# Spline features of a KAN layer: outer and inner cubes formed per pair of functions with GpSimd and PSUM operands

**Profile.** The page is one execution under the profiler, slowest core; times in us unless marked ns, Lnnn a source line. Parts: engine busy times, 40 slices in busy tenths (PEclk is TensorE's granted clock), DMA queues, the critical chain, the costliest instruction groups (busy, mean ns, idle before and its releaser), DMA issues.

```text
span 495.9 us, 4020 instructions
## 1 busy us (share of the span) xinstructions
PE 406.0 (82%) x1036; PEld 188.7 (38%) x1036; DVE 435.3 (88%) x548; ACT 374.1 (75%) x535; POOL 36.1 (7%) x46
## 2 busy tenths in 40 slices
PE   3999978497995699799999999955999945565574
PEld 2334544365581444344444444421444411221221
DVE  4999979653336899999999999999999999999996
ACT  1572355436357989998899989988998899989980
POOL 9100013022311200000000000000000000000000
PEclk9999999799788599999999999998899999988979
DMA  8500000000000000000000000000000000000000
GB/s 314 227 0 2 0 0 0 2 0 1 0 0 1 1 0 1 0 0 1 0 1 0 0 1 0 0 0 21 0 0 0 0 0 22 1 0 21 0 1 22
DMA packets 3200, 7.93 MB, mean 16 GB/s; under 512 B 368, under 2 KB 2672, under 8 KB 2928
## 3 DMA queue, kind: packets, MB, share of 16 engines
q1 hardware_dynamic: 2608, 7.08, 3.7%
q10 hardware_dynamic: 576, 0.66, 0.5%
HBM read 6.69 MB, written 1.05 MB: 16 GB/s over the span
## 4 chain that ended last, share of the span: by engine, by line
PE 47%; DVE 36%; ACT 7%; issue 6%; DVEq 2%; DMA 1%; SPq 0%; ACTq 0%
PE ps L957 13%; PE ps L985 12%; DVE arena L1268 10%; DVE arena L1266 10%; DVE arena L1283 6%; PE ps L754 5%; PE ps L736 3%; DVE arena L1285 3%; PE ps L865 2%; PE ps L884 2%; ACT x L613 2%; DVE arena L1260 2%; PE ps L765 2%; DMA x<-in_x 1%; PE ps L317 1%
## 5 line engine op out<-in xcount | busy, mean ns | idle before, releaser
L985 PE MATMUL ps<-arena,w 128*128 128x512 f32 (+1 forms) x288 | 138.3, 628 | 46.9 <-DVE arena L1283 35.3
L985 PEld LDWEIGHTS ps<-arena,w 128*128 128x128 f32 x288 | 54.4, 197 | 130.3 <-issue 91.3
L1268 DVE SCALAR_TENSOR_TENSOR arena<-arena,kn 128x1024 f32<-128x1024 f32 x80 | 103.2, 1290 | 0.0
L586 ACT ACTIVATE arena<-arena 128x1024 f32<-128x1024 f32 x80 | 83.9, 1049 | 25.4 <-DVE arena L1260 23.5
L957 PE MATMUL ps<-arena,w 128*128 (+1 forms) x216 | 96.8, 610 | 5.7 <-ACT arena L656 3.2
L1266 DVE TENSOR_TENSOR arena<-arena 128x1024 f32<-128x1024 f32 x80 | 97.6, 1220 | 0.0
L587 ACT ACTIVATE arena<-arena,kn 128x1024 f32<-128x1024 f32 x80 | 90.7, 1133 | 0.0
L613 ACT ACTIVATE x<-arena,neg_knots 128x512 f32 (+1 forms) x128 | 84.4, 707 | 0.0
L1283 DVE SCALAR_TENSOR_TENSOR arena<-arena 128x1024 f32 (+1 forms) x60 | 73.3, 1222 | 3.2 <-DVE arena L1268 2.9
L957 PEld LDWEIGHTS ps<-arena,w 128*128 128x128 f32 x216 | 42.0, 195 | 60.2 <-issue 56.2
L1260 DVE TENSOR_SCALAR arena<-x,kn 128x1024 f32<-128x1024 f32 x60 | 48.6, 809 | 2.2 <-ACT x L613 2.2
(11 more groups left out here) (169 smaller groups left out, 367.2 us busy)
## 6 DMA issues: line engine op xcount, KB each, us to landing
w<-in_w SPq DMA_DIRECT2D x2, 2304.0 KB, 13.4
x<-in_x SPq DMA_DIRECT2D x4, 256.0 KB, 5.5
out<-t SPq DMA_DIRECT2D x4, 256.0 KB, 2.2
arena<-in_wa ACTq DMA_DIRECT2D x1, 288.0 KB, 5.4
arena<-in_wb SPq DMA_DIRECT2D x1, 256.0 KB, 6.3
consts<-in_consts ACTq DMA_DIRECT2D x1, 192.0 KB, 4.0
arena<-in_consts ACTq DMA_DIRECT2D x1, 136.0 KB, 6.6
vecs<-in_vecs ACTq DMA_DIRECT2D x1, 28.0 KB, 5.7
```

The costliest lines, as they stand in the source:

```text
L586: nc.scalar.activation(outer[:, g], neg[:, g], ACT.Square).then_inc(s_uv, 1)
L985: ins = nc.tensor.matmul(out_bank(c), w2[:, m, k, :], operand(n0 + m, k), start=(m == 0 and k == 0), stop=(m == MT - 1 and k == SLOTS - 1))
L1268: nc.vector.scalar_tensor_tensor(inner[:, g], neg[:, g], kn[:, 0:1], inner[:, g], ALU.add if g < NG - 1 else ALU.subtract, ALU.mult)\
```

**Starting point.**

| what | value |
|---|---|
| median of 3 runs | 498.01 us (497.04 to 498.08) |
| profiled execution, its own time | 497.68 us |
| its span, first to last instruction | 495.9 us |
| mean granted TensorE clock | 0.941 |
| TensorE busy | 406.0 us (82%) |
| VectorE busy | 435.3 us (88%) |
| ScalarE busy | 374.1 us (75%) |
| GpSimd busy | 36.1 us (7%) |
| VectorE busy from 220 to 460 us | 237.6 of 240 us |
| ScalarE busy from 220 to 460 us | 220.0 of 240 us |

**Computes.**

```python
def b_splines(x, grid, k):            # k = 3, grid of 12 even knots, 8 functions
    x = x[..., None]
    bases = ((x >= grid[:-1]) & (x < grid[1:])).astype(x.dtype)
    for j in range(1, k + 1):
        left = (x - grid[:-(j + 1)]) / (grid[j:-1] - grid[:-(j + 1)])
        right = (grid[j + 1:] - x) / (grid[j + 1:] - grid[1:-j])
        bases = left * bases[..., :-1] + right * bases[..., 1:]
    return bases
def kan_layer(x, grid, w_base, w_spline):
    return silu(x) @ w_base.T + einsum('nig,oig->no', b_splines(x, grid, 3), w_spline)
...
t = t + kan_layer(kan_layer(_ln_t(t), grid, w1...), grid, w2...)
```

**Change tried.** The eight functions of a tile are split in two ways. For functions 0, 2, 4 and 6, ScalarE takes the distance, GpSimd clamps two distances in one 128x1024 operation, ScalarE squares them, and GpSimd multiplies to the outer cube; ScalarE writes the inner square to a PSUM bank, where VectorE turns it into the inner cube, then subtracts. For functions 1, 3, 5 and 7, GpSimd clamps the input itself to the support, ScalarE takes its distance into another PSUM bank and makes both squares from it, and VectorE makes both cubes and the difference. VectorE works in operations of 128x512 in place of 128x1024, and each has one tensor operand in PSUM and one in SBUF. TensorE waits for each function in place of each pair. One PSUM bank now takes the output sums of all chunks but the last, so the output tiles of a chunk wait for the sum before to be added; the loops of ScalarE and GpSimd are unrolled; and the order of the last layer-norm steps beside the first tiles is another.

```diff
         ring = take(RING, SLOTS, CH)
         h_sb = take(MT, CH)
-        neg = take(NG, GB, CH)
-        outer = take(NG, GB, CH)
-        inner = take(NG, GB, CH)
+        spline_space = used[0]
+        used[0] += 2 * CH
+
+        dist = take(GB, CH)
+        neg = take(2, GB, CH)
+        cube = take(2, GB, CH)
+        near = take(2, GB, CH)
+        outer = take(2, GB, CH)
+        inner = take(2, GB, CH)
+        late_xc = take(2, CH)
+        late_sq = take(2, CH)
+        assert used[0] <= late_end
...
+        P_BANK, S_BANK = 5, (7, 4)
 
         def hidden_features(m):
             return h_sb[:, bass.ds(m, 1), :].rearrange("p o n -> p (o n)")
 
-        def behind(what, n, g, lag):
-
-            if g >= lag:
-                what(n, g - lag)
+        def behind(what, n, h):
+
+            if h == 1:
+                what(n, 0)
             elif not isinstance(n, int) or n > 0:
-                what(n - 1, g + NG - lag)
+                what(n - 1, 1)
...
@@ -384,9 +409,38 @@
             scale_diag(3)
             ln_diag(pool, 1, 1)
 
+            def job(n, src):
+
+                for h in range(2):
+                    at = 2 * n + h
+                    pool.wait_ge(s_dist, GB * (at + 1))
+                    if not isinstance(n, int) or n > 0:
+
+                        pool.wait_ge(s_inner, GB * (at - 1))
+                        pool.wait_ge(s_peak, GB * (at - 1))
+                    nc.gpsimd.tensor_scalar(neg[:, h], dist, kn[:, 1:2], kn[:, 1:2], ALU.min, ALU.subtract).then_inc(s_neg, 1)
+                    for j in range(GB):
+                        knot = HALF * h + 2 * j + 3
+                        nc.gpsimd.tensor_scalar(near[:, h, j, :], src, high[:, knot:knot + 1], low[:, knot:knot + 1],
+                                                ALU.min, ALU.max).then_inc(s_near, 1)
+                    pool.wait_ge(s_nsq, at + 1)
+                    nc.gpsimd.tensor_tensor(cube[:, h], cube[:, h], neg[:, h], ALU.mult).then_inc(s_cube, 1)
+
+            def last_diags():
+                ln_diag(pool, 1, 2)
+                ln_diag(pool, 1, 3)
+
+            with pool.If(pool.value_load(uneven[0:1, 0:1], min_val=0, max_val=1) == 0):
+                job(0, chunk(xn, 0))
+                job(1, chunk(xn, 1))
+                last_diags()
+                for c in range(2, NC + 2):
+                    if 2 < c <= NC:
+                        job(hidden_tile(c - 1), chunk(xn, c - 1))
+                    for m in range(MT):
+                        job(output_tile(c - 2) + m, h_sb[:, m, :])
+            with pool.Else():
...
-            def ramp(n):
-
-                act.wait_ge(s_a3, NBAS * (n + 1))
-                if not isinstance(n, int) or n > 0:
-                    act.wait_ge(s_d5, 2 * NG * n)
-                nc.scalar.activation(neg[:, NG - 1], da[:, (NG - 1) % 2], ACT.Relu, bias=kn[:, 1:2], scale=-1.0)\
-                    .then_inc(s_ramp, 1)
-
-            def squares(n, g):
-
-                at = n * NG + g
-                if g < NG - 1:
-                    act.wait_ge(s_rp, (NG - 1) * n + g + 1)
-                    knot_bias = kn[:, 1:2]
+            def distances(n, h, src):
+
+                if later(n, h):
+                    act.wait_ge(s_neg, 2 * n + h)
+                for j in range(GB):
+                    knot = HALF * h + 2 * j + 2
+                    nc.scalar.activation(dist[:, j, :], src, ACT.Abs, bias=neg_knots[:, knot:knot + 1]).then_inc(s_dist, 1)
+
+            def outer_square(n, h):
+
+                act.wait_ge(s_neg, 2 * n + h + 1)
+                nc.scalar.activation(cube[:, h], neg[:, h], ACT.Square).then_inc(s_nsq, 1)
+
+            def function_pair(n, h, j):
+
+                at = 2 * n + h
+                if j == 0:
+                    if later(n, h):
+                        act.wait_ge(s_bas, HALF * at - 1)
+                    else:
+                        act.wait_ge(s_ln[1]["done"], 2)
+                        act.wait_ge(s_sv, NC)
                 else:
-                    act.wait_ge(s_ramp, n + 1)
-                    knot_bias = kn[:, 7:8]
-
-                if not isinstance(n, int) or n > 0:
-                    act.wait_ge(s_bas, at - NG + 1)
-                nc.scalar.activation(outer[:, g], neg[:, g], ACT.Square).then_inc(s_uv, 1)
-                nc.scalar.activation(inner[:, g], neg[:, g], ACT.Square, bias=knot_bias, scale=2.0).then_inc(s_uv, 1)
+                    act.wait_ge(s_bas, HALF * at + 1)
+                nc.scalar.activation(ps[:, P_BANK, :], neg[:, h, j, :], ACT.Square, bias=kn[:, 1:2], scale=2.0)\
+                    .then_inc(s_psq, 1)
+
+                knot = HALF * h + 2 * j + 3
+                act.wait_ge(s_near, GB * at + j + 1)
+                nc.scalar.activation(ps[:, S_BANK[j], :], near[:, h, j, :], ACT.Abs, bias=neg_knots[:, knot:knot + 1])\
+                    .then_inc(s_peak, 1)
+                act.wait_ge(s_peak, GB * at + j + 1)
+                nc.scalar.activation(outer[:, h, j, :], ps[:, S_BANK[j], :], ACT.Square, bias=kn[:, 7:8]).then_inc(s_ssq, 1)
+                nc.scalar.activation(inner[:, h, j, :], ps[:, S_BANK[j], :], ACT.Square, bias=kn[:, 7:8], scale=2.0)\
+                    .then_inc(s_ssq, 1)
 
             def ring_free(n):
...
+            def job(n, src, early=(), mid=(), end=()):
+
+                for h in range(2):
+                    if h == 1 and not (isinstance(n, int) and n == 0):
                         silu(n, src)
-
-                    for k in range(GB):
-                        knot = GB * g + k + 2
-                        nc.scalar.activation(da[:, g % 2, k, :], src, ACT.Abs, bias=neg_knots[:, knot:knot + 1])\
-                            .then_inc(s_a3, 1)
-                    for i, step in enumerate(beside.get(g, ())):
+                    distances(n, h, src)
+                    if h == 0:
+                        for step in early:
+                            step()
+                    behind(lambda n, h: function_pair(n, h, 0), n, h)
+                    outer_square(n, h)
+                    behind(lambda n, h: function_pair(n, h, 1), n, h)
+                    for step in (mid, end)[h]:
...
-                ln_var(pe, 1, c)
-            for c in range(2, NC):
-
-                pe.wait_ge(s_ln[1]["done"], c - 1)
-                ln_bcast(pe, 1, c)
...
@@ -977,8 +1035,12 @@
                 if isinstance(c, int) and c == 0:
 
                     pe.wait_ge(s_ln[1]["done"], NC)
-                if not isinstance(c, int) or c > 1:
-                    pe.wait_ge(s_o3, c - 1)
+                if isinstance(c, int) and c == NC - 1:
+
+                    pe.wait_ge(s_h3, MT * NC)
+                elif not isinstance(c, int) or c > 0:
+
+                    pe.wait_ge(s_o3, c)
                 for m in range(MT):
                     for k in range(SLOTS):
                         operands_ready(n0 + m, k)
...
             do.step(nc.vector.tensor_scalar(kn[:, 1:2], kn[:, 0:1], 2.0, None, ALU.mult))
-            do.step(nc.vector.tensor_scalar(kn[:, 7:8], kn[:, 0:1], -2.0, None, ALU.mult))
+            do.then(nc.vector.tensor_scalar(kn[:, 7:8], kn[:, 0:1], -2.0, None, ALU.mult))
+            grid = vecs[:, V_GRID:V_GRID + NKNOT]
+            do.step(nc.vector.tensor_scalar(low[:, :], grid, kn[:, 1:2], None, ALU.subtract))
...
-
-
-            def clamped(n, g):
-                dve.wait_ge(s_a3, GB * (n * NG + g + 1))
-                nc.vector.tensor_scalar(neg[:, g], da[:, g % 2], kn[:, 1:2], kn[:, 1:2], ALU.min, ALU.subtract).then_inc(s_rp, 1)
-
-            def cubes(n, g):
-
-                at = n * NG + g
-                dve.wait_ge(s_uv, 2 * at + 1)
-                nc.vector.tensor_tensor(outer[:, g], outer[:, g], neg[:, g], ALU.mult).then_inc(s_d5, 1)
-                dve.wait_ge(s_uv, 2 * at + 2)
-                nc.vector.scalar_tensor_tensor(inner[:, g], neg[:, g], kn[:, 0:1], inner[:, g],
-                                               ALU.add if g < NG - 1 else ALU.subtract, ALU.mult)\
-                    .then_inc(s_d5, 1)
-
-            def unused(n, j):
+                ln_inv(dve, 1, 2, 2)
+
+            def slot(n, k):
 
                 if not isinstance(n, int) or n >= RING:
-                    dve.wait_ge(s_used, (n - RING) * (NG + 1) + j + 1)
-
-            def splines(n, g):
-
-                dve.wait_ge(s_d5, 2 * (n * NG + g) + 2)
-                unused(n, g + 1)
-                o = ring[:, bass.ds(n % RING, 1), 1 + g * GB:1 + (g + 1) * GB, :].rearrange("p o k n -> p (o k) n")
-                if g < NG - 1:
-                    nc.vector.scalar_tensor_tensor(o, inner[:, g], 0.0, outer[:, g], ALU.min, ALU.subtract).then_inc(s_bas, 1)
-                else:
-                    nc.vector.scalar_tensor_tensor(o, inner[:, g], 0.0, outer[:, g], ALU.max, ALU.subtract, reverse1=True)\
-                        .then_inc(s_bas, 1)
-
-            def job(n, beside={}):
-
-                for g in range(NG):
```

(219 more changed lines are left out.)

66 lines of the change are left out of this document (26 added, 40 removed).

**Predicted.** VectorE bounds the spline stretch before, ScalarE after, at about 15.7 us per tile against about 16.3. 20 tiles x 0.6 us saves 12 us, start and end about even: 486 us from 498, range 472 to 508 us.

**Outcome.** Change in run time: +9.7%.

| what | before | after |
|---|---|---|
| median of the runs made together | 497.52 us | 545.99 us (544.16 to 546.35) |
| ratio, 95% interval | | 1.0967 [1.0937, 1.0997] |
| profiled execution: span | 495.9 us | 544.3 us |
| VectorE busy | 435.3 us | 393.0 us (72%) |
| ScalarE busy | 374.1 us | 380.7 us (70%) |

The change costs 48 us. The page of the kernel after shows where to look: from slice 16 on ScalarE and GpSimd have mostly sevens and eights, VectorE fives to eights, and no engine of the spline chain is busy all the time.

What follows compares the result with a forecast made beforehand.

Steps and rivals of the forecast that it cites:

- What bounds the kernel before: Spline stretch: VectorE has almost no idle time; a tile is about 16.3 us, twenty tiles some 326 of the 498 us.
- What a PSUM operand does to VectorE: VectorE's 128x512 operations: a PSUM operand shortens none; 752 ns with a scalar from SBUF, 686 without.
- VectorE's tile: Spline stretch after the change: 20 VectorE operations of 128x512 per tile, eight waiting for the one before, about 14 us.
- ScalarE at 15.7 us per tile: Spline stretch: ScalarE becomes the bound, 15.5 us of work per tile and some 0.2 for handoffs through one bank.
- GpSimd's terms: Per half tile: product 2.4 us, wide clamp 2.3, two narrow clamps 1.2 each; 7.1 us fits into 7.8.
- The form of the sum: Spline tiles: per-engine sums compared, GpSimd's 7.1 us against a half tile of 7.8, ScalarE bounding at about 15.7 per tile.
- Its strongest way to the other side: GpSimd a third longer beside busy VectorE: 9.4 us per half tile bounds, about 548 us; chance of slower overall 0.28.
- The start and the end: Kernel's two ends: filling the longer chain costs a few us, finer last steps give about as much back.

**Why the prediction was wrong.**

The forecast was 486 us; the kernel took 546. The main cause is one operation: GpSimd's clamp of 128x1024, which takes a minimum and subtracts, lasts 3.78 us and lies on a loop through ScalarE. With a maximum in place of the subtraction, which computes wrong values but keeps all else, it lasted 1.19 us and the whole kernel took 492.2 us, 54 us less than the change.

- **What bounds the kernel before: right.** The prediction put a tile at about 16.3 us of VectorE; outer cubes of successive groups start 4.19 us apart, 3.60 to 3.80 for the group without a clamp, and the mean over 18 tiles is 16.4 us.
- **What a PSUM operand does to VectorE: right; VectorE's tile: about 1 us too low.** The forecast took 752 ns and 686 ns from rows with such operands; they came out at 750 and 692. It put VectorE at 14 us per tile; with the short clamp a pair of functions takes 3.75 to 3.92 us in the loops, so 15.0 to 15.3 us, as a step that reads the result of the one before starts 0.24 us or more after its end there. In the unrolled first tiles the same step starts 0.03 to 0.11 us after it; what in the loops makes the difference was not tried. In the kernel after, it was hidden behind the loop through the clamp.
- **ScalarE at 15.7 us per tile: a little high.** With the short clamp, half tiles of 7.14 and 7.66 us make 14.8, and the copies add 0.3 in the mean. VectorE and ScalarE would have been almost level.
- **GpSimd's terms: the step that failed.** "A 128x1024 product 2.4 us, the wide clamp 2.3 and two narrow ones 1.2 each, 7.1 us against a half tile of 7.8. It fits." The product measured 2.35, the narrow clamps 0.76 each, the wide clamp 3.78. All three came from scaling: the clamps from an operation of 128x128 with other arithmetic (two multiplications, 373 ns), as if all operations with one tensor cost the same per column. Nor does the scaling come out of that row: in proportion to the columns it gives 3.0 and 1.5 us, which with the product is 8.4 us and more than the 7.8; the forecast took less and gave no reason. With the subtraction first and the minimum second it still took 3.70 us. The Trainium skill, GPSIMD Engine Reference, section 4.1, calls operations with one input "roughly line-rate", and section 3.1 gives 769 ns for 512 elements at best. This case's narrow clamp by minimum and maximum is close to that (763 ns for 128x512), but the wide one by minimum and maximum takes less than twice that time (1,192 ns for 128x1024), and the one with a subtraction is far slower (3,776 ns).
- **The form of the sum failed with it.** The prediction compared each engine's sum with the half tile. GpSimd's true sum, 3.78 + 1.50 + 2.35 = 7.6 us, still fits into 7.8, and GpSimd did idle 1.1 to 1.6 us per half tile. What bound was the chain distances, clamp, outer square, one pair of functions, next distances, 8.67 and 9.19 us in turn. ScalarE's steps in it are 4.9 or 5.4 us; during the clamp's 3.81 us ScalarE does its other pair of functions and then idles 1.42. With the 2.3 us that the forecast took for the clamp, the same chain is 7.2 or 7.7 us (an estimate from these times) and would not have bound: so the size of this one term turned the outcome, and comparing sums could not show that it would.
- **Its strongest way to the other side had the right time by luck, for a wrong reason.** It named 548 us, with GpSimd a third slower beside a busy VectorE. No slowdown of that kind appears: beside VectorE's operations with a PSUM operand the product lasts 2.35 us, less than two operations of 128x512, at 1.27 each in the kernel before.
- **The start and the end were taken as even.** The forecast priced filling the chain at the start at a few us, given back by finer last steps. Behind the start of its last outer cube the kernel needs 16.8 us, with six functions left for VectorE, where it was 9.2 with two left: the end got longer. TensorE's second hidden tile waited 23.2 us for the last copy of the hidden features, moved to the end of the third output tile. With that copy at the end of the second output tile, and nothing else changed, the kernel took 537.3 us, 8.7 less.

Left over: with the clamp on VectorE right behind the distances and the copy earlier, the kernel takes 498.9 us against 497.9 before. So the rest of the change taken as a whole, with half of the outer cubes on GpSimd and PSUM operands, brings nothing while VectorE clamps; VectorE is then again the bound, in operations of 512 columns that cost more per column than those of 1024 (0.75 us for 512 in the kernel after, 1.22 to 1.29 for 1024 in the kernel before). Whether the short clamp and the earlier copy together come below 492 us was not tried, nor was a kernel that clamps on GpSimd by minimum and maximum and still computes the right values; and why a subtraction is slow on GpSimd stays open, as does whether an addition or a multiplication of this width would be.

**What to carry to other kernels.**

When work moves to an idle engine, find a row with the same operation, operators and width, and if there is none count its duration as unknown; one step of it on a loop between two engines costs its full length, even where the engine's own sum fits. Write the loop down as a chain of start-to-start times (here 3.81 + 0.96 + 2.47 + 1.43) and compare that with the busy sums. Then look at the place in the order of each engine: the same 0.8 us clamp on VectorE gave 604 us between two pairs of functions and 509 us ahead of them.

**What the runs showed of the hardware.**

- GpSimd's operation with one tensor and two scalars, 128x1024 fp32: 1.19 us with minimum and maximum, 3.78 us with minimum and subtraction, 3.70 us with subtraction and minimum. VectorE does minimum and subtraction in 0.81 us (the kernel before).
- VectorE operations with one operand in PSUM left GpSimd alone: in the kernel after, each of its 40 products of 128x1024 took 2.34 to 2.37 us, whatever VectorE did beside it. A VectorE clamp that reads and writes only SBUF did not: where it met GpSimd's product, in the kernel with the clamp ahead of the pairs, it took 1.72 us in place of 0.81, from 161.06 to 162.78 us, and the product had ended at 162.23, and the narrow clamps rose from 763 to 822 and 886 ns in the mean. The Trainium skill, SBUF — State Buffer, section "SBUF: two separate sides", says that VectorE and GpSimd hold a shared port pair as an exclusive lock for a whole instruction when VectorE uses both ports, or reads two SBUF inputs against a GpSimd operation that reads SBUF. The trace agrees: the product, first to start, kept its 2.35 us, and the clamp ended 0.55 us behind it.
